# Latent attention's weight folds and latent transposes made one stage earlier, the first attention by groups, and filler products on the tensor engine

## The edit

1. `busy(bank, n)`: n products of `ones` with `ones` (128 x 128), whose result nothing reads, on PE: 11 before the layer norm's transposes of stage b, 8 of e, 9 of f, and 12 at the end of stage b before its last `turn_h`.
2. Stage a: PE issues `turn(n)` and then `values(n-2)`, DVE `turned(n)` and then `maxima(n+4)`.
3. Stage b: POOL masks pairs 0 and 1 alone, DVE 2 to 7; ACT takes the decays of pair 0 in turn -2 and of 1 to 7 at the end of turn -1. In every turn ACT's `turn_h(i-1)` comes before `level_y(i, 0)`.
4. `between_c_d` allocates `KM`, `wc` for all heads, `wlo`, `wkv`, `wo` already for stage c. There SP loads w64 whole, `wkv` and `wo`; PE makes the 16 latent transposes, the 32 key products (`keys_tensor`, four heads a call) and the first eight value products (`values_tensor`, two heads a call), ACT the copies. The other eight value products stand at the opening of stage d. Stage d loses all of them from its head loop.
5. Stage c: POOL's semaphore clears come after its three pows.

```diff
+        def busy(bank, n):
+            for _ in range(n):
+                nc.tensor.matmul(bank[:, 0:P], ones[:], ones[:], start=True, stop=True)
         def ln_tensor(n):
+            busy(bk[6], {1: 11, 4: 8, 5: 9}.get(n, 0))
             nc.tensor.wait_ge(s["ln_xn"], B * (n + 1))
...
+            LAG = 2
+            for n in range(4 * B):
+                turn(n)
+                if n >= LAG:
+                    values(n - LAG)
+            for n in range(4 * B - LAG, 4 * B):
+                values(n)
...
+            AHEAD = 4
+            for n in range(AHEAD):
+                maxima(n)
+            for n in range(4 * B):
+                turned(n)
+                if n + AHEAD < 4 * B:
+                    maxima(n + AHEAD)
+                if n == 6:
+                    output(0)
+            output(1)
...
                 if i == -2:
                     hide(0)
+                if i == -1:
+                    pool.wait_ge(np_done, 2)
                     hide(1)
-                if i == -1:
-                    hide(2)
-                    hide(3)
-                    hide(4)
...
+            env["busy"](PJ[0], 12)
             turn_h(PAIRS - 1, 0)
...
                 if solving:
                     gates(i, 0)
-                    level_y(i, 0, 0)
-                    level_y(i, 0, 1)
                 for x in range(2):
                     if behind:
                         turn_h(i - 1, x)
                 if solving:
+                    level_y(i, 0, 0)
+                    level_y(i, 0, 1)
...
                 if i == -2:
                     decays(0)
-                    decays(1)
                 if i == -1:
-                    for k in range(4, PAIRS):
+                    for k in range(1, PAIRS):
                         decays(k)
...
+            pool.wait_ge(ss_done, 1)
+            pool.tensor_tensor(rn[:, 0, :], ssg[:, 0, :], mhalf[:, 0:B], ALU.pow).then_inc(rn_done, 1)
...
             for spent in env["spent"]:
                 pool.sem_clear(spent)
-            pool.wait_ge(ss_done, 1)
-            pool.tensor_tensor(rn[:, 0, :], ssg[:, 0, :], mhalf[:, 0:B], ALU.pow).then_inc(rn_done, 1)
...
+            early["latents_tensor"]()
+            for k in range(3):
+                early["keys_tensor"](k, w64)
             pe.wait_ge(idb, 1)
             pe.wait_ge(xq_done, B)
...
+            early["keys_tensor"](3, w64)
             pe.wait_ge(tr_cp, 1)
             pe.wait_ge(wq_done, 2)
+            pe.wait_ge(early["kt_cp"], 4)
...
+            pe.wait_ge(early["wc_cp"], 4)
             for b in range(B):
+                if b:
+                    pe.wait_ge(tr_cp, 3)
+                for k in (2 * b, 2 * b + 1):
+                    early["values_tensor"](k)
                 turn(b)
+                if b == 0:
+                    pe.wait_ge(early["w_cp"], 2)
                 out(b)
...
+    def load(sp, w64):
+        sp.dma_start(w64[:], a["d_w64"].rearrange("h p n -> p h n")).then_inc(w["w64_in"], 16)
+        for half in range(2):
+            sp.dma_start(wkv[:, :, half, :], a["d_wkv"]).then_inc(w["tail_in"], 16)
+        sp.dma_start(wo[:], a["d_wo"]).then_inc(w["tail_in"], 16)
...
+    def keys_tensor(k, w64):
+        nc.tensor.wait_ge(w["w64_in"], 16)
+        if k == 3:
+            nc.tensor.wait_ge(w["wc_cp"], 1)
+        for n in range(8):
+            h, half = 4 * k + n // 2, n % 2
+            last = nc.tensor.matmul(WB[k][0:XQ, n * LAT:(n + 1) * LAT], w64[:, h, half * XQ:(half + 1) * XQ], w64[:, h, X_CQ:],
+                                    start=True, stop=True)
+        last.then_inc(w["wc_mm"], 1)
...
+    def values_tensor(k):
+        if k == 0:
+            nc.tensor.wait_ge(w["tail_in"], 48)
+        for hh in range(2):
+            h = 2 * k + hh
+            last = nc.tensor.matmul(FB[k][:, hh * D:(hh + 1) * D], wkv[:, h].rearrange("p t d -> p (t d)"), wo[:, h, :], start=True, stop=True)
+        last.then_inc(w["w_mm"], 1)
...
             def front1(h):
...
-                for half in range(2):
-                    last = pe.matmul(FB[0:XQ, TOK + half * P:TOK + (half + 1) * P].rearrange("p (b d) -> p b d", b=B),
-                                     w64[x][:, half * XQ:(half + 1) * XQ],
-                                     w64[x][:, X_CQ:].unsqueeze(1).to_broadcast([X_R, B, LAT]), start=True, stop=True)
...
             front1(0)
             front2(0)
+            early["values_tensor"](7)
             front3(0)
...
-                if b == 0 and 1 <= h <= FOLDS:
-                    fold(h - 1)
                 score(n)
```

More of the change, by code:

```diff
@@ L1496, in front3 @@
                 for half in range(2):
[L1497 removed]
+                    last = pe.matmul(FB[:, 0:TOK], wc[:, h, half, :], qr[:, half, :], start=(half == 0), stop=(half == 1))
                 last.then_inc(f3_mm, 1)
[L1500 to L1508 removed]
             def score(n):
@@ L1589, in _ @@
         def _(act):
-            for k in range(2):
-                act.wait_ge(kt_mm, 2 * k + 1)
-                act.copy(KM[k][:, 0:512], KB[2 * k]).then_inc(kt_act, 1)
+            for k in range(4, 7):
+                early["values_scalar"](k)
             env["ln_scalar"](3)
```

184 lines of the change are left out of this document (103 added, 81 removed).

## What the kernel has to compute

```python
x = x + L0_xattn(ln(x), ctx)   # 16 heads of 16, causal over the first 128 of the context   (stage a)
x = x + L0_attn(ln(x))         # gated delta rule, 16 q/k heads, 32 v heads                 (stage b)
x = x + L0_ffn(ln(x))          # ternary weights, quantised activations, two gelus          (stage c)
x = x + L1_xattn(ln(x), ctx)   # latent attention, 16 heads                                 (stage d)
x = x + L1_attn(ln(x))         # attention with a low-rank cache                            (stage e)
x = x + L1_ffn(ln(x))          # two of eight experts                                       (stage f)

# L1_xattn:
q_hk  = (hidden_q @ Wq.T).reshape(B, S, 16, 128)
q_big = rope(einsum('bshk,hkq->bshq', q_hk, w_kc_q))          # 192 wide
kv_r  = rope(kv_c)                                            # latents, 64 wide
q_r   = einsum('bshq,hqr->bhsr', q_big, W_qr)
k_r   = einsum('bld,hdr->bhlr', kv_r, W_kr)
attn  = softmax(einsum('bhsr,bhlr->bhsl', q_r, k_r))
ctx_c = einsum('bhsl,bld->bhsd', attn, kv_r)
ctx   = einsum('bhsd,hkd->bhsk', ctx_c, w_kc_kv)
return ctx.reshape(B, S, 2048) @ Wo.T
```

## Where the time went without the edit

| | |
|---|---|
| median of 3 runs | 883.21 us (881.78, 883.21, 892.46) |
| profiled execution | 887.37 us, its span 885.6 us |
| PE busy, all of the span | 747.6 us (84%) |
| DVE, ACT, POOL busy | 510.3, 373.2, 180.6 us |
| stage a, from first to last instruction | 4.8 to 61.8 |
| stage b | 62.3 to 400.6 |
| stage c | 400.9 to 434.0 |
| stage d | 434.3 to 722.7 |
| stage e | 723.2 to 809.5 |
| stage f | 810 to 885 |

### Its profile

The page is one execution under the profiler, slowest core; times in us unless marked ns, Lnnn a source line. Parts: engine busy times, 40 slices in busy tenths (PEclk is TensorE's granted clock), DMA queues, the critical chain, the costliest instruction groups (busy, mean ns, idle before and its releaser), DMA issues. The chain is left out here.

```text
span 885.6 us, 14636 instructions
## 1 busy us (share of the span) xinstructions
PE 747.6 (84%) x5423; PEld 565.9 (64%) x5424; DVE 510.3 (58%) x1250; ACT 373.2 (42%) x1020; POOL 180.6 (20%) x363
## 2 busy tenths in 40 slices
PE   5856558999999988772479999999999989886998
PEld 3744446887887867560347667666767777664655
DVE  1536665769878873533536665566666425663561
ACT  1504874456456445223225545545555423221220
POOL 1012883156545633000000000000000010000000
PEclk9657868999999999775569999999999999996999
DMA  5003212633133112000393111110201034000000
GB/s 195 1 0 137 109 53 81 226 106 101 28 93 104 22 46 59 24 1 0 113 287 65 22 39 21 26 34 20 40 20 13 7 104 188 1 1 0 1 0 13
DMA packets 44454, 53.21 MB, mean 60 GB/s; under 512 B 29120, under 2 KB 34368, under 8 KB 43136
## 3 DMA queue, kind: packets, MB, share of 16 engines
q1 hardware_dynamic: 43104, 50.16, 18.5%
q0 software_dynamic: 1280, 2.12, 2.3%
HBM read 50.90 MB, written 1.36 MB: 59 GB/s over the span
## 5 line engine op out<-in xcount | busy, mean ns | idle before, releaser
L1606 ACT COPY d_Pt<-bank 128x512 f32<-128x512 f32 x96 | 51.6, 589 | 102.2 <-PE bank L1529 102.2
L1681 DVE TENSOR_REDUCE d_nm<-scores 128x1 f32<-128x1024 f32 x64 | 75.4, 1219 | 20.4 <-PE scores L1522 20.4
L1050 DVE SCALAR_TENSOR_TENSOR b_yc<-b_cpad,b_slab,b_yc 128x256 f32<-128x256 f32 x192 | 79.9, 488 | 0.0
L1618 ACT ACTIVATE d_Pr<-scores,d_negm 128x1024 f32<-128x1024 f32 x64 | 70.7, 1109 | 17.7 <-DVE d_negm L1684 17.7
L1529 PEld LDWEIGHTS bank<-cst,d_Pr 128*128 128x128 f32 x512 | 56.2, 141 | 29.1 <-issue 24.7
L1529 PE MATMUL bank<-cst,d_Pr 128*128 128x128 f32 x512 | 69.2, 278 | 0.4 <-DVE d_Pt L1658 0.4
L1522 PE MATMUL scores<-d_KM,d_Q 64*128 64x512 f32 x256 | 65.4, 630 | 2.0 <-ACT d_Q L1597 2.0
L661 PE MATMUL bank<-xnT,b_slab 128*128 128x256 f32 x256 | 63.9, 401 | 2.1 <-ACT b_cpad L900 2.1
L1542 PE MATMUL bank<-d_Pt,d_KV 128*64 128x128 f32 x1024 | 63.0, 276 | 0.0
L1542 PEld LDWEIGHTS bank<-d_Pt,d_KV 128*64 128x64 f32 x1024 | 55.2, 137 | 7.8 <-issue 5.8
L661 PEld LDWEIGHTS bank<-xnT,b_slab 128*128 128x128 f32 x256 | 51.4, 206 | 10.3 <-issue 2.7
(11 more groups left out here) (327 smaller groups left out, 1551.1 us busy)
## 6 DMA issues: line engine op xcount, KB each, us to landing
b_slab<-in_b_slab SPq DMA_DIRECT2D x16, 520.0 KB, 3.7
b_wz<-in_b_wz SPq DMA_DIRECT2D x16, 256.0 KB, 3.7
b_wo<-in_b_wo SPq DMA_DIRECT2D x16, 256.0 KB, 2.9
d_w<-in_d_w SPq DMA_DIRECT2D x16, 224.0 KB, 2.5
b_DT<-b_cs SPq DMA_DIRECT2D x2, 1536.0 KB, 10.4
f_w<-in_f_w SPq DMA_DIRECT2D x3, 896.0 KB, 10.0
c_w<-in_c_w SPq DMA_DIRECT2D x2, 1024.0 KB, 6.2
d_wo<-in_d_wo SPq DMA_DIRECT2D x1, 2048.0 KB, 8.2
```

The lines of the kernel that those rows point to most:

```text
L1050: last = dve.scalar_tensor_tensor(yc[x][:, ch], src, tap, yc[x][:, ch], ALU.mult, ALU.add)
L1606: act.copy(Pt[g][:].rearrange("p j q -> p (j q)"), TP[g % 2]).then_inc(pt_cp[g % 2], 1)
L1618: act.activation(Pr[b][:, keys], scores[:, 2 * k:2 * k + 2, :].rearrange("p g k -> p (g k)"), ACT.Exp, bias=negm[:, b:b + 1], accum_out=su ...
L1681: last = dve.tensor_reduce(nm2[:, b, k:k + 1], scores[:, 2 * k:2 * k + 2, :].rearrange("p g k -> p (g k)"), AX, ALU.max, negate=True)
```

## A guess before measuring

PE was taken to bound stage d's head loop, busy 236.06 of 240 us. The terms sum to -35.9 against the profiled 887.37, giving 851.5, scaled by 883.21/887.37 and put at 847 us; range 836 to 860.

## Measured

The kernel now needs 4.0% less time.

The changed kernel takes 852.14 us (median of 4 runs, 846.31 to 858.84) against 885.55 for the kernel before on the same chip (4 runs): a ratio of 0.9597, with a 95% interval of 0.9551 to 0.9642. A second set of runs gave 853.0 and 0.9637 (0.9603 to 0.967). Forecast were 847 and, against the profiled execution, 851.5/887.37 = 0.9596. By the ratio the total came out as forecast, but in part by luck: several of its terms did not come out, and they made up for one another. In microseconds 852.14 lies 5 above 847.

A forecast was written before the change was run, and what follows sets the result against it.

The forecast's parts named there:

- Heads, -17.0: Stage d's head loop: value and key folds leave PE's queue, taken whole, -17.0 us; bounds -18 and -15.
- Stage a, -5.0: Stage a: turns and values by group, 2.86 us each at half clock, last value at 50.1, -5.0 us.
- full-clock rival: Stage a: PE returns to full clock, 8.7 us more gain, 839 us in all; chance 0.17.
- Start of stage b, -2.8: Stage b's opening: fillers hold the clock, masks and decays move, L750 waits until about 135; -2.8 us, bounds +0.4 and -4.5.
- hT, -3.3: Stage b: hT copy before level_y; five turns at 0.25, last two at 1.03, -3.3 us; bounds -1.5 and -7.4.
- End of stage b, -2.9: Stage b's end: twelve dummies fill PE's hole; L733 gives 2.41, L719 about 0.5, -2.9 us; bounds 0 and -2.9.
- Stage c, +3.0: Stage c: added folds and transposes, partly hidden in PE's wait, cost +3.0 us; bounds -1 and +6.5.
- Start of stage d, -7.5: Stage d's opening: norm -3.8, key fold -1.2, clock rising sooner -2.5, together -7.5 us; bounds -2.7 and -11.5.
- half-clock rival for the loop: Stage d's head loop stays at half clock, each such head 14.6 us more; five give 920 us; chance 0.02.
- e, +1.8, and f, -2.2: Starts of e and f: e's dummies stand in the way, +1.8 us; f's L2035 gains with clock held, -2.2.
- folds paid in c: PE held by w64 and at half clock: c +6.5, d -2.7, 12.9 us back, 860 us; chance 0.16.
- dummies don't hold the clock: Fillers without effect: ends of b and f give nothing, b's start loses 2.8; 7.9 back, 855 us; chance 0.07.

The follow-up runs named there:

- combined_fill_a: The combined variant with two fillers ahead of each group's values in stage a, 16 in all; ratio 0.9535 to the kernel before, stage a 61.12 us.
- gaps_filled: Changed kernel with fillers over the rest of PE's gaps at both ends of stage b, none in stage e; 847.74 us, ratio 0.9539 to the kernel before.
- combined: Changed kernel with w64 first in quarters, other fold weights held back, stage b's gaps filled, no fillers in e; ratio 0.9499 to the kernel before.
- combined_again: The combined variant unchanged, a second profile and more times; median 848.04 us, ratio 0.9546 to the kernel before.
- hT_as_before: Changed kernel without fillers, with ACT's hT copy behind level_y as before; 862.62 us, ratio 0.9714 to the kernel before.

## Review

### Why the prediction was right or wrong, point by point

**Heads, -17.0: right mechanism, a little large.** The copies d_Q of heads 1 to 15 span 691.55 - 469.69 = 221.86 before and 660.90 - 454.09 = 206.81 after, -15.05: the bound that I gave for the case that the other half of each head takes a part back. The six heads without a value fold gave 0.60 each, just what was forecast for the key fold. The 2 us that are missing lie in the eight heads that lost both folds: 1.43 each instead of 1.68. One of them makes up half of it, and there PE waits 0.69 for ACT's exps (`d_Pr`), which the prediction hadn't named; for the rest the cause isn't shown.

**Stage a, -5.0: right mechanism, mis-sized; -6.8 and, alone, -7.3.** The step that failed is the price of a group: I added the durations of two rows, 1.11 + 1.75, although I had said myself that the distance of starts is what counts. Rows of PE overlap, and by starts a group weighs 2.46. The clock stayed at 0.50, so the full-clock rival fell. The Trainium skill, "TensorE: Matmul & The Clock Gate", "What's actually happening", has activity release the throttle; 7.00 busy us of 7.00 at 0.50 in the changed kernel (18 us without a gap in all, 29.77 to 48.09), and 24 us of it in combined_fill_a, go against that rule as far as it is read as "PE busy".

**Start of stage b, -2.8: wrong; +0.9** (L788 against X of stage a: 77.87 for 76.95). Two steps failed. The fillers didn't hold the clock: 6.16 for the 3.69 assumed. And the queue behind the decays was missed: I had ACT's run of decays end just ahead of what L750 needs by DMA, and it ended where forecast, relative to stage a's gain (by luck: it ends 3.2 sooner still in gaps_filled, where the clock holds); but behind it on ACT stand the `b_cpad` copies, on which a projection of 3.75 us waits that PE has ahead of L788. I had asked what waits for ACT's decays, not what PE queues behind them. With the gaps filled, L789 starts 74.68 behind X, 3.2 sooner than here and 2.3 sooner than before, so the clock's part of the term (3.2) was there to be had; in combined and combined_again it is 76.40 and 76.31, as the fillers themselves ran late there.

**hT, -3.3: near in size, but not by the steps of the sum.** Alone it is -2.3 in the profile and -3.1 by the medians. That the settled turns barely move came true (0.1 each for the 0.25 forecast). The split failed: I gave 0.25 to each of five turns and 1.03 to each of the last two, but the first three steps gave 1.62, 1.50 and 0.68, and the end of the stage took 1.7 back, with a lower clock in its longest loss. So the size is luck in part. Undone in the changed kernel without fillers the step costs more, and there the excess lies in the last turns and in stage e. In turn 0 of the changed kernel a stretch at half clock ate what it should have given.

**End of stage b, -2.9: half.** L719 to X went from 9.26 to 8.11, -1.15: the transposes were at full clock, the projection was not (5.41 for the 3.69 assumed). The step that failed is again that the fillers cover the stretch; PE's waits behind them (0.54, 0.57 and 0.78) were left out. With these filled it takes 3.72.

**Stage c, +3.0: too little, +5.7.** The bound of 6.5 held. Two terms failed. w64's landing was put at 6 by the row of c_w, which is the median of two transfers of the same size issued one behind the other; here it took 8.5 with three megabytes issued behind it. The key products came at half clock, 7.87, above the 7.2 that I had for that. The -2.7 of the moved clears fell away behind them, as the sum allowed.

**Start of stage d, -7.5: right mechanism, too small.** X to the first score went from 20.72 to 11.76, -8.96, and the first head, which the prediction counted here, gave 3.03 more (d_Q to d_Q 15.83, then 12.80): -12.0 in all, just beyond the bound of -11.5. X to the first transposes gave 4.28 for the 3.8 forecast. The term that was mis-sized is the clock's, put at 2.5: the stage and its loop opened at full clock (four transposes in 0.66 for 1.11). The half-clock rival for the loop fell.

**e, +1.8, and f, -2.2.** In the two profiles of the changed kernel e is +5.1 and +1.4, f -3.1 and -0.9. The forecast lies between; what is above it in e is a fall of the clock as the stage opens, which hT_as_before and gaps_filled show without a filler. In f the clock was assumed to hold, and it held in one of the two.

**Sum.** The profile's -28.6 falls short of -35.9 by 7.3: +2.0 in the heads, +3.7 at the start of b, +1.8 at its end, +1.0 between them, +2.7 in c, +3.3 in e, against -1.8 in a, -4.5 in the opening of d with the first head, and -0.9 in f. The other executions were 4 to 13 us shorter than the profiled one, and by the ratio the total agrees: 0.9597 and 0.9637 against 0.9596. That it agrees so closely is luck, since profile against profile the sum missed by a fifth. The rivals: "folds paid in c" came true in c and not in d; "dummies don't hold the clock" came true for both ends of b, and by the times for the whole kernel, which takes 853.67 without any of them. In c and b these cost 8.2 us against the forecast, of which d's opening and stage a gave 6.3 back.

### What to carry to other kernels

Price a step in a queue by the distance of starts, not by a row's duration, and when a run of work is put on an engine, ask also what stands behind it there and what the waiting engine has queued ahead of the product that you watch. Work moved into another stage's wait is free only when its data are there: divide its transfer by first use, so that the first products wait for the first part alone, and hold back what isn't needed yet (the two together gave 4.4 us of 5.7 here). Fillers that leave later gaps open are a gamble, and by the times those of this change bring nothing. Fillers that close the gaps kept both projections of stage b at full clock in four profiles of four, though in two of these they ran late themselves; in a stage that was already gapless they only cost.

### What the runs showed of the hardware

PE can be busy without a gap and stay at half clock: 18 us in stage a with its values by group, 24 us with fillers among them. Two executions of one kernel can differ by a stretch of 10 us at half clock, which here is worth some 4 us in turn 0 of stage b (the first hT copy 30.0 or 34.4 behind the first triangle product, in combined and combined_again) and some 4 in stage e (88.08 and 91.87 in the changed kernel). That such stretches are what separates 846 from 859 us for the changed kernel is likely but not shown, since only two of its executions have a profile; the mean granted clock of those two times was 0.935 and 0.916, but an execution of 854.47 had 0.913. A difference of a few microseconds between two single profiles doesn't show what an edit does. A transfer of 1 MB took 8.5 us with 3 MB issued behind it; in quarters, with nothing behind them, the first landed in 3.8 and all of it in 7.7.
